# Attention on one core: another order on TensorE, normalisation on ScalarE, output bias as a product, probabilities transposed on 64-row tiles

### What does this kernel compute?

```python
# layer 0 (layer 2: no q/k/v/output bias, a relative bias on the scores; layer 3: side inputs on the scores)
h = layernorm(x)
q, k, v = h @ Wq + bq, ctx @ Wk + bk, ctx @ Wv + bv      # split in 16 heads of 8
scores = einsum('bhqd,bhkd->bhqk', q, k) / sqrt(8)
attn = softmax(scores)
out = einsum('bhqk,bhkd->bhqd', attn, v)                  # heads joined again
x = x + out @ Wo + bo                                     # bo in layers 0 and 3
```

### What does the change do?

Four things change in the attentions. On PE, `values` comes after `apply_probs(odd)` and `project_out(even)` instead of before them, and `project_out(odd)` comes before `scores` instead of after it; on ACT the copy for `catT` of the even tile comes before `v_copy`. The normalisation of rows goes from POOL to ACT for a = 0 and 1, as scale and bias of an activation, with the bias made by two small POOL operations; for a = 2 it stays on DVE and moves from behind `evacuate` to the end of the body, one chunk further ahead. The output bias is no longer added to x by POOL: PE adds it in PSUM with a product of the identity and the bias rows. The 8 transposes of 128x128 of a tile's probabilities become 16, each of 64 rows (one batch) by 128, and the two PSUM banks now hold one batch each, so that both are complete only at the end. The diff without its bookkeeping of semaphores and the reshaped loops of POOL:

```diff
-        pT = [sb(f"pT{n}", [P, 8, P]) for n in range(2)]
+        pT = [sb(f"pT{n}", [P, 2, 8, S]) for n in range(2)]
...
             def transposes(i):
                 pe.wait_ge(a_exp, i + 1)
-                for half in range(2):
-                    if i:
-                        pe.wait_ge(a_pc, 2 * i - 1 + half)
-                    for j in range(4 * half, 4 * half + 4):
-                        r = tr(pe, psT[:, half, j % 4 * P:(j % 4 + 1) * P],
-                               sc[i % 4][:, 2 * j:2 * j + 2, :].rearrange("p h k -> p (h k)"), P)
-                    r.then_inc(a_tr, 1)
+                if i:
+                    pe.wait_ge(a_pc, 2 * i)
+                for j in range(8):
+                    for b in range(2):
+                        q = slice(b * S, (b + 1) * S)
+                        r = nc.tensor.transpose(psT[:, b, j * S:(j + 1) * S],
+                                                sc[i % 4][q, 2 * j:2 * j + 2, :].rearrange("p h k -> p (h k)"), ident[q, q])
+                        if j == 7:
+                            r.then_inc(a_tr, 1)
             def apply_probs(i):
@@ -723,7 +724,7 @@
                 for j in range(8):
                     hs = slice(2 * j, 2 * j + 2)
                     for b in range(2):
-                        r = mm(o[b * S:(b + 1) * S, hs, :], pT[i % 2][:, j, b * S:(b + 1) * S], vals[i // 2 % 2][:, i % 2, b, hs, :], start=True, stop=True)
+                        r = mm(o[b * S:(b + 1) * S, hs, :], pT[i % 2][:, b, j, :], vals[i // 2 % 2][:, i % 2, b, hs, :], start=True, stop=True)
                 r.then_inc(a_pv, 1)
             def cat_transpose(i):
@@ -735,15 +736,21 @@
                 out_at = tail_bank[i % 2][:, 0:P]
                 if a == 0:
                     pe.wait_ge(a_cat, i + 1)
-                    for h2 in range(2):
-                        r = mm(out_at, cat[i % 2][:, h2, :], wo0[:, h2, :], start=(h2 == 0), stop=(h2 == 1))
                 else:
                     pe.wait_ge(a_ct, i - 15)
-                    r = mm(out_at, catT[i % 2][:, :], wo2[:, :] if a == 1 else w3T[:, 3, :], start=True, stop=True)
+                if a != 1:
+                    mm(out_at, ident[:, :], bias_out[:, a // 2, :], start=True, stop=False)
+                if a == 0:
+                    for h2 in range(2):
+                        r = mm(out_at, cat[i % 2][:, h2, :], wo0[:, h2, :], start=False, stop=(h2 == 1))
+                else:
+                    r = mm(out_at, catT[i % 2][:, :], wo2[:, :] if a == 1 else w3T[:, 3, :], start=(a == 1), stop=True)
                 r.then_inc(a_out, 1)
             def attention(a):
                 first = 8 * a
+                if a != 1:
+                    pe.wait_ge(setup_ev, job_done("bias0" if a == 0 else "bias3"))
                 if a == 0:
                     ln_transposes(0)
...
@@ -764,8 +771,6 @@
                         transposes(odd)
                     if c < 6:
                         project(a, cg + 2)
-                    if c < 7:
-                        values(a, cg + 1)
                     if c:
                         if a:
                             cat_transpose(even)
@@ -773,8 +778,12 @@
                             pe.wait_ge(ctx_summed, 2)
                         apply_probs(odd)
                         project_out(a, even)
+                    if c < 7:
+                        values(a, cg + 1)
+                    if c:
                         if a:
                             cat_transpose(odd)
+                        project_out(a, odd)
                     if c < 7:
                         scores(cg + 1)
                     if a == 0 and c == 0:
@@ -782,8 +791,6 @@
                         for t in range(TILES):
                             r = mm(psC[:, 2 * t:2 * t + 2], tok_in[:, t * P:(t + 1) * P], dup_mask[:, 0:2 * DH:DH], start=True, stop=True)
                         r.then_inc(ctx_summed, 1)
-                    if c:
-                        project_out(a, odd)
                     transposes(2 * cg)
                 even, odd = 16 * a + 14, 16 * a + 15
                 transposes(odd)
@@ -1024,6 +1031,15 @@
                     yield NAMES[n]
             list(copy_jobs(0, FIRST))
+            def normalise_rows(c, cg):
+                ac.wait_ge(a_rstd, 3 * cg + 3)
+                ac.wait_ge(a_lnp, cg)
+                for t in range(2):
+                    last = act(xnA[:, t, :], x[:, c * CH + t * D:c * CH + (t + 1) * D], ACT.Identity,
+                               bias=rsA[:, cg % 2, t, 2:3], scale=rsA[:, cg % 2, t, 1:2])
+                last.then_inc(a_xn, 1)
             def ln_copy(cg):
                 ac.wait_ge(a_lnp, cg + 1)
@@ -1073,7 +1089,7 @@
                     ac.wait_ge(a_pv, i - 1)
                 for half in range(2):
                     ac.wait_ge(a_tr, 2 * i + half + 1)
-                    act(pT[i % 2][:, 4 * half:4 * half + 4, :].rearrange("p j q -> p (j q)"), psT[:, half, :],
+                    act(pT[i % 2][:, half, :, :].rearrange("p j q -> p (j q)"), psT[:, half, :],
                         ACT.Copy).then_inc(a_pc, 1)
             def cat_copy(i):
@@ -1092,8 +1108,12 @@
                     ac.wait_ge(pad_added, 4)
                 qk_copy(a, first)
                 v_copy(first)
+                if a != 2:
+                    normalise_rows(1, first + 1)
                 ln_copy(first + 1)
                 qk_copy(a, first + 1)
+                if a != 2:
+                    normalise_rows(2, first + 2)
                 for c in range(8):
                     cg = first + c
                     even, odd = 2 * cg - 2, 2 * cg - 1
@@ -1106,15 +1126,18 @@
                         p_copy(odd)
                     if c < 6:
                         qk_copy(a, cg + 2)
+                    if c and a:
+                        cat_copy(even)
                     if c < 7:
                         v_copy(cg + 1)
                     if c and a:
-                        cat_copy(even)
                         cat_copy(odd)
                     if a == 0 and c == 0:
                         ac.wait_ge(ctx_summed, 1)
                         act(ctx_sum[:, :], psC[:, 0:B], ACT.Copy).then_inc(ctx_summed, 1)
                     exponent(a, 2 * cg)
+                    if c < 5 and a != 2:
+                        normalise_rows(c + 3, cg + 3)
                 even, odd = 16 * a + 14, 16 * a + 15
                 p_copy(even)
                 exponent(a, odd)
...
-            def normalise_rows(c, cg):
-                pool.wait_ge(a_rstd, 2 * cg + 2)
-                pool.wait_ge(a_lnp, cg)
+                pool.wait_ge(a_rstd, 3 * cg + 2)
                 for t in range(2):
-                    last = nc.gpsimd.tensor_scalar(xnA[:, t, :], x[:, c * CH + t * D:c * CH + (t + 1) * D],
-                                                   mvA[:, cg % 2, t, 0:1], rsA[:, cg % 2, t, 1:2], ALU.subtract, ALU.mult)
-                last.then_inc(a_xn, 1)
+                    last = nc.gpsimd.tensor_scalar(rs[:, t, 2:3], mvA[:, cg % 2, t, 0:1], rs[:, t, 1:2], -1.0, ALU.mult, ALU.mult)
+                last.then_inc(a_rstd, 1)
...
-            def add_bias(c, a):
-                pool.wait_ge(a_xn, 8 * a + c + 1)
-                xs = x[:, c * CH:(c + 1) * CH].rearrange("p (t d) -> p t d", t=2)
-                nc.gpsimd.tensor_tensor(xs, xs, bias_out[:, a // 2, :].unsqueeze(1).broadcast_to([P, 2, D]), ALU.add).then_inc(a_xb, 1)
...
@@ -1581,8 +1586,6 @@
             def residual(a, i):
                 v.wait_ge(a_out, i + 1)
-                if a != 1:
-                    v.wait_ge(a_xb, i // 2 + (1 if a == 0 else -7))
                 ii = i % 16
                 xs = x[:, ii * D:(ii + 1) * D]
                 tt(xs, xs, tail_bank[i % 2][:, 0:P], ALU.add).then_inc(a_x, 1)
@@ -1601,12 +1604,13 @@
                     normalise_rows(0, 0)
                 if a == 1:
                     v.wait_ge(rel_in, 32)
-                wait_x(1)
-                a_stats(1, 8 * a + 1)
-                wait_x(2)
+                for c in range(1, 3):
+                    wait_x(c)
+                    a_stats(c, 8 * a + c)
                 if a == 2:
                     normalise_rows(1, 8 * a + 1)
-                a_stats(2, 8 * a + 2)
+                wait_x(3)
+                a_stats(3, 8 * a + 3)
                 if a == 0:
                     ternary_in()
@@ -1618,20 +1622,22 @@
                     cg = 8 * a + c
                     even, odd = 2 * cg - 2, 2 * cg - 1
                     evacuate(a, cg)
-                    if c < 6 and a == 2:
-                        normalise_rows(c + 2, cg + 2)
+                    if c == 0 and a == 2:
+                        normalise_rows(2, cg + 2)
                     if c:
                         concat(a, even)
                     maximum(2 * cg)
                     maximum(2 * cg + 1)
                     if c:
                         concat(a, odd)
-                    if c < 5:
```

(32 more changed lines are left out.)

### What does the profiler show before the change?

How to read it: one execution, slowest core, us unless ns; L and a number is a source line. 1 busy time by engine, 2 the same in 40 slices (tenths; PEclk the granted TensorE clock), 3 DMA queues, 4 the chain that set the end, 5 groups by cost and what they waited for, 6 DMA issues and landing times.

```text
span 749.9 us, 14835 instructions
## 1 busy us (share of the span) xinstructions
PE 557.6 (74%) x5041; PEld 418.1 (56%) x5041; DVE 373.3 (50%) x1118; ACT 295.6 (39%) x621; POOL 366.2 (49%) x389
## 2 busy tenths in 40 slices
PE   3688887548997389777877986878776608999880
PEld 2477776415776247566665654656655307855550
DVE  2627887730443676466563254565558202333333
ACT  2226663113332033265553435666532204454440
POOL 0648964550344332678633256877633760035451
PEclk8559997555999589799995995898965658999996
DMA  7550000046210970000000004736001211112226
GB/s 173 131 174 3 2 2 4 20 96 109 50 53 19 205 109 1 1 2 3 1 2 1 1 1 65 105 59 103 13 2 43 64 50 33 40 35 72 65 60 168
DMA packets 86382, 40.06 MB, mean 53 GB/s; under 512 B 48560, under 2 KB 82543, under 8 KB 86310
## 3 DMA queue, kind: packets, MB, share of 16 engines
q1 hardware_dynamic: 77478, 30.66, 19.4%
q0 software_dynamic: 3584, 6.36, 2.7%
q10 hardware_dynamic: 5248, 2.11, 2.0%
HBM read 28.99 MB, written 10.11 MB: 52 GB/s over the span
## 4 chain that ended last, share of the span: by engine, by line
PE 61%; DVE 9%; ACT 8%; issue 8%; another core or an unknown queue 6%; POOL 3%; DMA 2%; SPq 2%; ACTq 1%; POOLq 0%; DVEq 0%
PE psC L931 9%; PE psT L356 6%; PE psS L908 6%; PE psL L356 4%; PE psC L726 3%; PE psO L726 3%; PE psQ L702 3%; PE psS L685 3%; ACT pT L1076 3%; PE psO L356 3%; PE psS L822 3%; PE psT L838 3%; PE psQ L674 2%; PE psQ L675 2%
## 5 line engine op out<-in xcount | busy, mean ns | idle before, releaser
L1398 POOL DMA_INDIRECT results<-work x64 | 62.2, 972 | 135.2 <-DVE work L1847 116.2
L1303 POOL TENSOR_TENSOR work<-work,mx 128x1024 f32<-128x1024 f32 x48 | 90.6, 1904 | 67.4 <-DVE mx L1560 67.4
L931 PE MATMUL psC<-expert_w,hT 128*128 (+2 forms) x480 | 72.9, 289 | 26.9 <-DVE x L1845 14.2
L931 PEld LDWEIGHTS psC<-expert_w,hT 88*128 88x128 f32 (+1 forms) x480 | 61.3, 196 | 34.4 <-issue 31.8
L1076 ACT ACTIVATE pT<-psT 128x512 f32<-128x512 f32 x96 | 53.3, 595 | 42.1 <-PE psT L356 40.8
L356 PE MATMUL psT<-first_tab,work 128*128 128x128 f32 x384 | 60.9, 310 | 8.4 <-ACT work L1069 8.3
L1398 POOL DMA_INDIRECT dispatched<-pay,slot x48 | 47.7, 994 | 30.3 <-DVE slot L1793 16.2
L356 PEld LDWEIGHTS psT<-first_tab,work 128*128 128x128 f32 x384 | 51.2, 162 | 12.1 <-ACT work L1069 11.6
L908 PE MATMUL psS<-expert_w,xnF 128*128 x128 | 57.3, 530 | 0.1
L1560 DVE TENSOR_REDUCE mx<-work 128x16 f32<-128x1024 f32 x48 | 56.1, 1210 | 0.3
L1069 ACT ACTIVATE work<-work 128x1024 f32<-128x1024 f32 x48 | 50.6, 1054 | 3.4 <-POOL work L1303 3.2
(11 more groups left out here) (304 smaller groups left out, 1248.4 us busy)
## 6 DMA issues: line engine op xcount, KB each, us to landing
pay<-in_fside_Bx16xSxS SPq DMA_DIRECT2D x32, 256.0 KB, 5.4
work<-dispatched SPq DMA_DIRECT2D x64, 65.0 KB
pay<-results SPq DMA_DIRECT2D x12, 256.0 KB, 4.6
expert_w<-in_L_ffn_W SPq DMA_DIRECT2D x1, 2048.0 KB, 8.9
expert_w<-in_L_ffn_W SPq DMA_DIRECT2D x8, 256.0 KB, 6.4
dispatched<-pad_row SPq DMA_DIRECT2D x17, 65.0 KB, 1.7
tok_in<-batch_scratch ACTq DMA_DIRECT2D x2, 512.0 KB, 7.9
results<-work POOLq DMA_INDIRECT x64
```

The source lines that it names most:

```text
L931: r = mm(psC[:, 0:D], hbT[q % 2][0:kk, f * P:(f + 1) * P], w, start=(f == 0), stop=(f == chunks - 1))
L1303: nc.gpsimd.tensor_tensor(sc[m], sc[m], mx[m][:, :].unsqueeze(2).broadcast_to([P, H, S]), ALU.subtract).then_inc(a_sub, 1)
L1398: nc.gpsimd.indirect_dma_start(dst, bass.IndirectOffsetOnAxis(ap=places, axis=0), src, None, bounds_check=limit, oob_is_err=False).then_in ...
```

### What were the times without the change?

| what | us |
|---|---|
| median of 3 runs (range) | 750.43 (748.38 to 751.29) |
| the profiled execution, its span | 751.65, 749.9 |
| busy in the span: PE, DVE, ACT, POOL | 557.6, 373.3, 295.6, 366.2 |
| a = 0, 56.70 to 104.60 us (5 bodies of about 9.59): PE, DVE, ACT, POOL busy; granted clock | 42.04, 39.24, 30.62, 40.65; 1.00 |
| a = 1, 319.00 to 379.90 us (bodies of about 10.61): the same | 48.57, 37.58, 37.11, 42.91; 0.97 |
| a = 2, 472.00 to 525.00 us (bodies of 12.5 to 13.6): the same | 41.37, 31.78, 32.58, 41.42; 0.84 |

### What was predicted before the run?

TensorE and the copies it waits for were taken to bound the kernel. Terms of +4, 0, -4 and -2 us gave about 748 us with half-time transposes, 762 us with later copies (+14); forecast 756 us, between 742 and 767.

### Faster or slower?

The kernel now needs 7.1% more time.

The changed kernel takes 807.15 us (median of 10 runs, 798.32 to 823.84) against 751.11 us (746.29 to 756.74) for the kernel before: a ratio of 1.0708, 95% interval 1.0657 to 1.0758. The ratios in this document leave out the profiled execution and those more than 1.5% above the fastest of the rest, so they aren't exactly the ratios of the medians. The change made the kernel slower, and by 40 us more than the upper end of the predicted range.

The account below looks back on a forecast made before the run.

Parts of the forecast that it names:

- the transposes decide the sign: Transposes of the probabilities: paired 64-row tiles either take half the time, about 748 us, or near 0.95 us, about +14 us.
- The second price: Weight loads hold transposes near 0.95 us; both copies start 0.4 us later, over some 22 bodies: about +14 us, slightly likelier.
- the slower clock for one wait of the third attention: Third attention: TensorE's wait of 1.52 us for VectorE's normalisation leaves the path, and the slower clock behind it.
- the bad case: Transposes held near 0.95 us by weight loads: 762 us with a little more idle time, thought slightly likelier.
- +4, 0, -4 and -2: Terms in us besides the transposes: first attention's loop, second attention, third attention, and faster normalisation at the starts.
- The loop of the first attention: a = 0: body loses the hidden odd output product, gains the even one with bias; 0.6 us longer, times seven: +4 us.
- The second attention: a = 1: even output product no longer waits for the copy of the values, the odd one waits behind it: about 0.
- The third attention: a = 2: VectorE's 1.68 us normalisation leaves the path, values wait behind copies; 0.9 us less in five bodies: -4 us.
- The starts: Starts of the attentions: faster normalisation, -2 us.

### Why was the prediction wrong?

**The main cause of the outcome.** TensorE's clock. With the 64-row transposes and the new order together the granted clock stays near 0.5, its level of 1.2 GHz, for most of the second attention and much of the third, where the kernel before gets the full clock back. With only the transposes put back the changed kernel took 767.2 us instead of 807.15, at a mean clock of 0.829 instead of 0.746; with only the order put back it took 789.6 us. The transposes alone on the kernel before cost 28 us (780.5 against 752.25). The order alone took 755.56 to 781.85 us in four runs, 14 us more by the median. In the second attention a body of the changed kernel takes 16.47 us at the lower clock; at the full one it took 10.53 us, read where that clock was granted, with discarded transposes added in a wait. With these added in 18 of the 24 bodies, where TensorE waits for the copies of the probabilities, the kernel became some 21 us (full array) and 18 us (64-row tiles) faster.

**The step that failed** is the one that said the transposes decide the sign, and priced them as time on the path alone: either half the time and a kernel at 748 us, or hardly shorter and 14 us more by a later start of the copies. (The second price was also added up too small: 0.4 us twice in each of 22 bodies is 17.6 us.) The pairs did run side by side, in 0.71 us instead of 1.04, which is two thirds and not half. On the path that changed nearly nothing, since the copies start 0.10 us later and the product with them: the body became 0.17 us longer by it (9.76 against 9.59), some 4 us in 24 bodies. What did change is that TensorE's wait ahead of that product grew from 0.80 to 1.23 us. The saved work became idle time, and with it the clock fell: the transposes cost 28 us alone, of which some 4 lie on the path, and 40 us with the rest of the change. The prediction named the slower clock for one wait of the third attention and "a little more idle time" for the bad case; it had no term for a clock that stays down. The trace of before had the warning in it, as its second attention ran at 0.97 in its steady bodies and at 0.70 behind them:

```profile
379.90:405.60 25.70, 19.84 (x255) 15.73 (x254) 10.94 (x28) 11.18 (x21) 8.77 (x6) 0.70 0.01 1
```

**The transposes didn't decide the sign either.** Without them the prediction's terms add up to 2 us less than before (+4, 0, -4 and -2). With the 128x128 transposes put back in the changed kernel it was 15 us slower than the kernel before. Its mean clock in the profiled run was 0.829 against 0.806, so this part of the miss isn't a lower clock over the run; it is mainly work and waits on the path. The parts below say where it lies.

**What holds it down.** The busy share of the page isn't enough to tell. These are bodies of the changed kernel in the first attention at the full clock and in the second at the lower one:

```profile
71.49:102.41 30.92, 26.46 (x488) 21.27 (x487) 24.62 (x63) 20.65 (x40) 19.57 (x26) 1.00 0.01 3
346.20:379.14 32.94, 28.88 (x313) 21.54 (x312) 13.87 (x33) 14.22 (x31) 13.97 (x21) 0.50 0.00 1
```

PE is busy for 86% of the first stretch and for 88% of the second, because each instruction takes longer there. So a high busy share at the lower clock is no sign that the clock will come back. The Trainium skill (TensorE: Matmul & The Clock Gate, Part 1: The HAM clock gate, What's actually happening) says that "the default state is throttled, and activity releases the throttle"; the fillers agree, as with added activity the clock came back in some bodies (1.00 over the last two of the second attention, against 0.53 over the last four without the filler). Why it comes back in one body and not in another stays open. So does whether the 64-row tiles matter only by the idle time that they leave: fillers on the full array and on 64-row tiles gave back 21 and 18 us, too near each other to tell, and neither gave back the 40 us of the old transposes.

**The loop of the first attention**: forecast 0.6 us longer a body without the transposes. With the 128x128 transposes in the changed kernel it was 0.47 (10.06 against 9.59), with the new order alone 0.24 (9.83), and in the changed kernel 0.72 (10.31). The reasoning held: the even output product with its bias and the wait for the copy of the values lie on the path, and the odd output product fills that wait.

**The second attention**: forecast about 0. That was nearly right at the full clock: a body took 10.39 us with the 128x128 transposes put back and 10.53 us with the 64-row ones and the discarded transposes, against 10.61 before. It was wrong by 35 us in the profile since that clock wasn't granted.

**The third attention**: forecast 4 us less by taking VectorE's normalisation off the path. With the 128x128 transposes in the changed kernel, the stretch from the first to the last of its eight products of the context took 81.70 us against 77.89. These are four steady bodies each, of the kernel before and of that kernel:

```profile
469.26:522.04 52.78, 41.15 (x561) 32.88 (x560) 32.98 (x74) 33.30 (x65) 40.87 (x29) 0.85 0.55 82
```

```profile
481.93:536.68 54.75, 42.74 (x578) 34.16 (x576) 30.16 (x68) 31.64 (x65) 36.89 (x28) 0.88 0.43 65
```

They are 2 us longer at a slightly higher clock. The wait behind the normalisation is gone, but others stand in the body. First the kernel before, then that kernel:

```profile
500.60 0.49 PE L742 MATMUL psO<-w3T,catT 128*128 128x128 f32 x2 [1.27 <-ACT catT L1083]
```

```profile
510.30 1.92 ACT L1061 ACTIVATE k_heads<-psQ,bk_heads,first_tab 128x256 f32<-128x256 f32 x4
...
512.09 0.30 ACT L1097 ACTIVATE catT<-psO 128x128 f32<-128x128 f32 x1
...
512.44 0.80 PE L740 MATMUL psO<-bias_out,first_tab 128*128 128x128 f32 x2 [1.40 <-ACT catT L1097]
...
513.59 1.98 PE L684 MATMUL psS<-w3T,ctxT 128*64 128x128 f32 x16
...
516.78 0.49 PE L740 MATMUL psC<-bias_out,first_tab 128*128 128x128 f32 x2 [0.80 <-ACT catT L1097]
```

TensorE waited 1.27 us for the even tile's copy for catT before and waits 1.40 us now, behind the four head copies on ACT. New is the wait of 0.80 us for the odd tile's copy, and `values` lies behind the first wait and runs at the lower clock (1.98 us). So the slower clock did not leave the body with the normalisation wait, as the prediction had it. It moved behind the wait for catT.

**The starts**: forecast 2 us less. In the first attention the second product of the context came at 37.20 us against 31.48, and counted from the first one 4.8 us later. The timeline of the changed kernel:

```profile
26.34 0.88 ACT L1040 ACTIVATE xnA<-x,rsA 128x128 f32<-128x128 f32 x2 [1.85 <-POOL rsA L1315]
...
27.25 0.25 DVE L1510 BATCH_NORM_AGGREGATE mvA<-stA 128x2 f32<-128x6 f32 x2 [7.08 <-ACT xnA L1040]
...
33.49 0.76 DVE L1550 SCALAR_TENSOR_TENSOR work<-psQ,cap 128x256 f32<-128x256 f32 x2
```

VectorE's statistics now run one chunk further ahead. The third set waits for the rows that ACT normalises, and that wait stands ahead of some 6 us of weight and mask preparation; so VectorE takes up the first scores at 33.49 us instead of 27.77. With the transposes put back this loss stays (37.56 us), and with the new order alone on the kernel before it isn't there (31.66 us). With 4.4 us in the second attention (70.34 against 65.94 us between its first and last context product; it lies ahead of the steady bodies, where the mean clock was 0.59 against 0.76 from the second to the fourth of them) and the 3.8 us of the third it makes up most of the 15 us by which the kernel with the transposes put back is still slower. How much of this is the normalisation and how much the bias product no run tells apart.

**Transposes on row tiles.** The Trainium skill (TensorEngine Tiling (Array Packing), PSUM Bottleneck) says in effect that tiling speeds up TensorE and not the emptying of PSUM. The trace agrees: 0.33 us less for the transposes, 1.08 us for the two copies as before, and the product starts no sooner behind them.

### What carries over to other kernels?

Before work is taken from TensorE where it waits anyway, ask what the saved time becomes: if it becomes idle time, it buys nothing on the path and can cost the clock of the whole stage. Here 0.33 us saved on a tile's transposes went with 28 us more. Read the granted clock by stage before and after, compare bodies of the same clock first, and only then count microseconds on the path; a stage whose clock already falls now and then, as the second attention's did here before the change, has little room for more waiting. To test whether a slow stage is a matter of the clock, add discarded TensorE work in the wait: a kernel that gets faster with it answers the question, and one that doesn't leaves it open.

### What did the runs show that was not expected?

- A stage can settle in a slow pattern: the bodies of the second attention repeated at 16.47 us, with a granted clock of 0.50 throughout and PE busy for 88%, where bodies took 10.53 us at the full clock even with a filler of discarded transposes.
- With the 64-row transposes alone the bodies of that attention repeated every 13.87 us over three bodies with a mean clock of 0.75, so the clock changed level within each body.
- The two parts of the change on TensorE cost more in company: 28 and 14 us alone on the kernel before, 40 and 18 us when taken back from the whole (the 14 us by the median of four runs from 755.56 to 781.85 us). The rest of the change, normalisation and bias, makes up 9 us on top of the 64-row transposes (789.6 against 780.5 us). On top of the new order with the old transposes it makes up 1 us by the medians (767.2 against 766.1 us) and 9 us between the profiled executions (764.13 against 755.56 us).
- Six discarded 128x128 transposes took TensorE's wait ahead of the product from 1.23 to 0.42 us and did not move the product, which still starts 1.94 us after the first transpose (392.73 to 394.67 us).
